# How the block of engine programs ends: with GpSimd's drain, or with semaphores alone

### Which function is being tuned?

```python
x = x + gnn(layernorm(x), adj, adj, ...)         # relu(msg_in + msg_out + msg_loop)
x = x + ffn(layernorm(x), Wg, bg, W1, b1, W2, b2)

def ffn(x, ...):
    top_w, top_i = top_k(xf @ Wg + bg, 2)
    w_dense = sum(one_hot(top_i, 8) * softmax(top_w)[..., None], axis=1)
    for e in range(8):
        h = gelu(xf @ W1[e] + b1[e])
        out = out + w_dense[:, e:e+1] * (h @ W2[e] + b2[e])
```

### What was edited?

The block is opened with an option. [...] The engines' programs are the same in both. SyncE's last waits, which stay, are shown below the diff.

```diff
-        block = ctx.enter_context(nc.Block())
+        block = ctx.enter_context(nc.Block(no_gpsimd_drain=True))
```

### What did one profiled run look like?

One profiled execution on the slowest core, in us unless ns is written; L12 is line 12 of the kernel. 1 busy time (PEld: TensorE's weight loads), 2 busy tenths in 40 slices (PEclk: granted clock), 3 DMA queues, 4 the chain that ended last, 5 costly groups with the idle time before them and its releaser, 6 DMA issues.

```text
span 738.4 us, 17622 instructions
## 1 busy us (share of the span) xinstructions
PE 657.4 (89%) x4878; PEld 598.6 (81%) x4878; DVE 617.8 (84%) x2056; ACT 525.4 (71%) x1470; POOL 500.8 (68%) x469
## 2 busy tenths in 40 slices
PE   6879888998873979999998999999999999999990
PEld 4646666666562879888998999998999999999990
DVE  4899999999997658777887888887888888888881
ACT  5689999999961646666666767766767767767760
POOL 2652767767767857675776776777777777777773
PEclk9999999899955889999999999999999999999996
DMA  8999994547223567599569655499764444444310
GB/s 296 348 369 275 352 324 152 195 147 313 95 87 109 184 175 249 196 339 320 166 213 356 189 163 156 138 325 378 226 168 120 131 122 121 131 124 119 102 40 29
DMA packets 82040, 148.47 MB, mean 201 GB/s; under 512 B 32247, under 2 KB 36352, under 8 KB 81936
## 3 DMA queue, kind: packets, MB, share of 16 engines
q1 hardware_dynamic: 62576, 100.37, 44.3%
q0 software_dynamic: 18496, 46.70, 17.5%
q10 hardware_dynamic: 864, 0.21, 0.1%
HBM read 92.37 MB, written 57.23 MB: 203 GB/s over the span
## 4 chain that ended last, share of the span: by engine, by line
PE 58%; ACT 18%; DMA 8%; DVE 6%; issue 4%; POOL 3%; SPq 1%; POOLq 0%; ACTq 0%; DVEq 0%
PE bank L1391 8%; PE bank L1403 8%; PE bank L1392 8%; PE bank L1393 8%; PE bank L1408 8%; PE bank L1404 8%; DMA row<-rows 7%; ACT hs L687 5%; ACT row L696 5%; PE bank L1377 4%; ACT t_loop L678 4%; PE bank L1419 4%; ACT t_in L671 3%; POOL rows L591 2%; PE bank L1277 1%
## 5 line engine op out<-in xcount | busy, mean ns | idle before, releaser
L756 ACT ACTIVATE act_f<-bank,b_t 128x256 f32<-128x256 f32 x560 | 220.0, 476 | 7.8 <-PE bank L1393 1.6
L637 POOL DMA_INDIRECT rows<-row,to_row x140 | 167.2, 1194 | 74.0 <-issue 51.9
L634 POOL DMA_INDIRECT out_dram<-row,to_row x140 | 168.0, 1200 | 60.2 <-issue 56.4
L591 POOL DMA_INDIRECT rows<-row,slot_low x128 | 136.4, 1066 | 64.5 <-issue 34.8
L1228 DVE TENSOR_TENSOR act_lo<-act_f,act_hi 128x1024 fp32r<-128x1024 f32 x140 | 171.6, 1225 | 4.8
L746 ACT ACTIVATE in_hi<-bank 128x256 fp32r<-128x256 f32 x140 | 53.9, 385 | 154.9 <-PE bank L1377 154.9
L1223 DVE CAST act_hi<-act_f 128x1024 fp32r<-128x1024 f32 x140 | 97.8, 699 | 69.8 <-ACT act_f L756 69.6
L1391 PE MATMUL bank<-in_hi,w_t 128*128 128x256 f32 x376 | 113.5, 302 | 0.0
L1392 PE MATMUL bank<-in_lo,w_t 128*128 128x256 f32 x376 | 105.5, 281 | 0.0
L1393 PE MATMUL bank<-in_hi,w_t 128*128 128x256 f32 x376 | 105.5, 281 | 0.0
L1403 PE MATMUL bank<-act_hi,w_t 128*128 128x256 f32 x376 | 101.2, 303 | 0.2 <-DVE act_hi L1223 0.2
(11 more groups left out here) (225 smaller groups left out, 1658.9 us busy)
## 6 DMA issues: line engine op xcount, KB each, us to landing
row<-rows SPq DMA_DIRECT2D x140, 260.0 KB, 3.7
w_t<-w_split SPq DMA_DIRECT2D x38, 512.0 KB, 6.7
w_up<-w_split SPq DMA_DIRECT2D x18, 512.0 KB, 7.0
xs<-in_x_dram SPq DMA_DIRECT2D x16, 512.0 KB, 5.0
x_t<-in_x_turned_dram SPq DMA_DIRECT2D x16, 512.0 KB, 6.2
rows<-ends_rep SPq DMA_DIRECT2D x15, 260.0 KB, 7.8
b_t<-in_biases_dram SPq DMA_DIRECT2D x140, 2.5 KB
rows<-row,to_row POOLq DMA_INDIRECT x140, 3.7
```

Of the source, the lines that this page charges most:

```text
L591: pool.indirect_dma_start(out=rows, out_offset=bass.IndirectOffsetOnAxis(ap=slot_low[:, r, b:b + 1], axis=0), in_=row[:, r, b, :], in_offs ...
L634: pool.indirect_dma_start(out=out_rows, out_offset=at, in_=got[:, g, j, P:2 * P], in_offset=None, bounds_check=TOKENS - 1, oob_is_err=Fals ...
L637: pool.indirect_dma_start(out=rows, out_offset=at, in_=got[:, g, j, :], in_offset=None, bounds_check=NROWS - 1, oob_is_err=False).then_inc ...
L756: last = act.activation(act_f[:, s, c, :], ps_h(t, half)[:, i, :], ACT.Gelu, bias=b_t[:, w, c:c + 1])
```

### What were the times without the change?

| what | value |
|---|---|
| time, median of 3 runs | 737.63 us (737.33 to 738.52) |
| span of the profiled execution | 738.4 us |
| TensorE matmul busy | 657.4 us (89%) |
| VectorE busy | 617.8 us (84%) |
| ScalarE busy | 525.4 us (71%) |
| GpSimd busy | 500.8 us (68%) |

### What was predicted before the run?

TensorE and the chain behind it were taken to bound the kernel up to its last unit, untouched by the change. Half of the unexplained 7.2 us tail would go: 737.6 - 3.6 = 734.0 us, range 731.0 to 737.9 us.

### What happened to the run time?

The kernel now needs 1.0% less time.

The changed kernel takes 732.36 us (median of 4 runs, 727.90 to 735.18) beside 737.48 us before. The ratio is 0.9899, 95% interval 0.9855 to 0.9942, which is 7.4 us less (4.3 to 10.7). Timed again it was 732.11 us and 0.990 (0.9862 to 0.9939). The medians alone lie closer together, by 5.1 us, and by 5.4 us when timed again (737.55 us before). The single runs of both kernels scatter by several us, so the size of the effect is read from the trace, from the end of the last scatter on.

The account below looks back on a forecast made before the run.

Parts of the forecast that it names:

- The ceiling: Behind the last scatter: if the drain filled the whole 7.2 us left after the landing, the change would bring 730.4 us.
- the barrier: At the program's end: the meeting of the five engines, without a trace row, sharing 7.2 us with drain and closing.
- the closing of the program: Behind the last scatter: whatever closes the program, without a trace row; some fixed work expected to stay, its share open.
- a meeting by semaphores: At the program's end: a plain meeting of engines should take a few times the issue gap of 0.30 us.
- theory 1e: Follow-up theory: the drain retires entries waiting in a ring, 0.16 us and 0.08 us per scatter, falling near 84.

### Why was the prediction wrong?

**The main cause of the outcome.** The block of engine programs ended with a drain on GpSimd that took 9.3 us, all of it behind the last scatter, and the change takes it away. Only the landing of the last rows (1.8 us, the wait until the last scatter has signalled) stays in its place: the stretch from the last scatter to the end fell from 9.46 to 2.06 us, which is 7.4 us, or 1.0% of the time. With one drain put back at GpSimd's end, and all else left as the change made it, the stretch was 9.4 us again and the kernel took 739.14 us, ratio 1.0012.

**What held.** Nothing but the tail, the stretch behind the last scatter, changes: on all engines the same program runs before it. The drain begins with the end of the last scatter and runs beside the landing (a tail of 9.4 us, and of 11.15 us where GpSimd waits for the landing first), so the gain is the drain less the landing. The ceiling worked out for that, 7.2 us, was within 0.2 us of the 7.4 us by which the tail fell. It had the landing 0.5 us too long (2.3 us behind the end of the last scatter, measured 1.8).

**The step that failed** is the size of the drain. The prediction had 7.2 us behind the landing to share among the drain, the barrier and the closing of the program, had no row for any, and gave the drain half: 3.6 us, for 734.0 us. The reason given was that a meeting by semaphores and some fixed closing work stay, which left them the other 3.6 us. That was the author's estimate; no run shows either by itself, and whatever stays takes 0.3 us: in the changed kernel 2.06 us are left, of which the landing is 1.8. The drain took 9.3 us, and 7.5 us of that lay beyond the landing. The gain is 7.4 us by the trace and by the ratio, twice the forecast one. By the medians it is 5.1 us. That the median, 732.36 us, lies within 2 us of the forecast is in part luck of single runs that scatter from 727.90 to 735.18 us.

**Why the drain is so long.** It isn't a fixed price, and its 9.3 us aren't waiting for transfers. With no software DMA before it, a drain on GpSimd cost 0.08 us. A drain leaves no row; it was read as the idle time between two small memsets on GpSimd, one before and one behind it. Behind a wait for all landings it still took 9.32 us. With counted scatters before it, all landed and all on one semaphore, the gap that it left was 0.15 us and 0.082 us for each scatter since the last drain: 1.45 us at 16, 5.37 at 64, 9.29 at 112, the same for rows of 512 and of 1040 bytes where both were run. At 128 it fell to 1.36 us and rose again. It behaves as if each software DMA left an entry that someone has to clear, in a store (the ring of theory 1e) that holds 113 scatters' worth and is cleared when it is full, or by a drain. That reading is an inference; two things are measured that bear it out, the curve, and an idle time of 3.1 us or more on GpSimd, in place of 0.30, just before the 114th scatter behind a drain and, where the group was long enough, the 227th. With 16 semaphores in turn the fall is smaller (98 gone) and no such idle time shows; in the kernel, two scatters to each of 16 semaphores, 84 go at a time behind a drain. Why is open. This kernel issues 408 scatters and 8 loads through the same queue, and its 9.32 us are what the curve gives for 112, its highest point. How it comes to 112 from its start isn't explained either. With eight scatters more, earlier in the program and on a semaphore of their own, it ended lower: the kernel before then took 735.63 us, ratio 0.9956, with a tail of 4.9 us. One drain more, in the first pass, lowered the tail too (737.66 us, ratio 0.9964, tail 6.4 us): 158 scatters then lay between it and the last drain, of which by the count of 84 above 74 were left, 6.2 us.

**An end slower than before** had a chance of 0.03 in the prediction. It could have come if the closing of the program had to do the drain's work, now behind the landing. It did not happen: the tail of the changed kernel leaves 0.3 us for it, and what lies outside the span was only 0.4 us longer on average when both kernels were timed again (2.3 against 1.8 us). Whether the work is done before the next launch, outside the time, no run here shows.

### What carries over to other kernels?

If another engine already waits for the landing of every output, as SyncE does here, the drain on GpSimd at the end only added time, and the trace gave what it was worth before any change: the stretch from the last instruction to the end of the span, less the landing, came to 7.2 us, and 7.4 were gained. Where the drain stayed, its price depended on the software DMAs issued since the last one (0.082 us each, up to 9.3 us here, then a fall), and one drain earlier, in the first pass, took part of it off the end (a tail of 6.4 us in place of 9.46). Where a stretch has no rows, bracket the suspect between two small memsets and read the gap, rather than divide the stretch by guess.

### What did the runs show that was not expected?

- The drain's cost over the count of scatters is a saw, a straight rise and then a fall: 9.29 us behind 112 scatters, 1.36 us behind 128. More work (eight scatters) made the kernel before faster by 0.4% (0.2 to 0.7%).
- With one semaphore the fall shows in the trace as 3.1 us of idle time on GpSimd before the 114th scatter, in place of 0.30. With 16 semaphores it doesn't show.
- With 16 semaphores in turn in place of one, 140 scatters left 15 more for the drain (3.57 us against 2.35); in the kernel, with 16 semaphores and two scatters each, 29 more (4.72 us). In the kernel's units 84 had gone at each fall, which fits 134, 140, 158 and 200 scatters since a drain.
- A kernel whose program is the same up to there began its unit phase at 261.79, 262.19 and 263.45 us in three executions. A change of 1% in the tail is found more surely in the tail than in the total.
